# The row loop of SyncE in the first graph stage handed to GpSimd's gathers

**Profiler page.** One profiled execution on the slowest core, in us unless ns is written; L12 is line 12 of the kernel. 1 busy time (PEld: TensorE's weight loads), 2 busy tenths in 40 slices (PEclk: granted clock), 3 DMA queues, 4 the chain that ended last, 5 costly groups with the idle time before them and its releaser, 6 DMA issues. The chain is left out here.

```text
span 6592.9 us, 86521 instructions
## 1 busy us (share of the span) xinstructions
PE 3949.3 (60%) x20836; PEld 3263.0 (49%) x20836; DVE 1805.2 (27%) x6710; ACT 1083.7 (16%) x2322; POOL 3132.4 (48%) x3282
## 2 busy tenths in 40 slices
PE   2645545555555654555599417666666666666667
PEld 2545545545544544544588314444444444444446
DVE  5323323332332332333366401111111111111112
ACT  2000000000000100000156201111111111111112
POOL 5544454444544444445122445555555555555552
PEclk6666666666666666666699757787877777778778
DMA  5222222222222222222211323333333333333331
GB/s 156 80 77 74 79 84 73 76 77 71 85 76 75 79 76 82 74 75 82 61 55 48 114 77 90 88 94 88 90 91 90 91 89 92 90 91 89 92 90 45
DMA packets 252250, 544.96 MB, mean 83 GB/s; under 512 B 67245, under 2 KB 120880, under 8 KB 252054
## 3 DMA queue, kind: packets, MB, share of 16 engines
q0 software_dynamic: 153040, 424.00, 22.8%
q10 hardware_dynamic: 50316, 66.06, 3.0%
q1 hardware_dynamic: 48698, 53.01, 2.6%
HBM read 482.51 MB, written 60.30 MB: 82 GB/s over the span
## 5 line engine op out<-in xcount | busy, mean ns | idle before, releaser
L720 POOL DMA_INDIRECT ring<-xn,index x1564 | 1479.8, 946 | 1629.2 <-ACT index L733 1168.7
L1756 POOL DMA_INDIRECT ring<-table,index x1591 | 1519.2, 955 | 1275.2 <-ACT index L1772 820.3
L852 PE MATMUL bank<-spare,ring 128*128 128x64 f32 x6448 | 933.6, 311 | 629.8 <-issue 318.1
L852 PEld LDWEIGHTS bank<-spare,ring 128*128 128x128 f32 x6448 | 918.7, 229 | 615.5 <-issue 333.3
L1956 PE MATMUL bank<-ring,acc 128*32 128x264 f32 x3232 | 512.8, 596 | 570.1 <-issue 382.0
L1826 ACT ACTIVATE ework<-bank,bn 128x256 f32<-128x256 f32 x800 | 401.2, 561 | 1900.5 <-remote 1434.7
L867 PE MATMUL bank<-wblk,cells 128*128 128x128 f32 x1632 | 364.2, 380 | 423.5 <-issue 423.0
L1956 PEld LDWEIGHTS bank<-ring,acc 128*32 128x32 f32 x3232 | 186.5, 153 | 856.2 <-issue 724.4
L955 DVE TENSOR_TENSOR spare<-spare,bank 128x128 f32 x800 | 230.3, 288 | 1366.7 <-DMA ring<-in_edge_weight 704.8
L867 PEld LDWEIGHTS bank<-wblk,cells 128*128 128x128 f32 x1632 | 334.2, 291 | 502.3 <-issue 502.0
L743 ACT COPY spare<-bank 128x256 f32<-128x256 f32 x101 | 37.6, 372 | 2859.5 <-PE bank L867 2859.5
(11 more groups left out here) (274 smaller groups left out, 3168.2 us busy)
## 6 DMA issues: line engine op xcount, KB each, us to landing
ring<-table SPq DMA_DIRECT2D x3200, 1.0 KB
ring<-xn SPq DMA_DIRECT2D x3072, 1.0 KB
ring<-table,index POOLq DMA_INDIRECT x1591
ring<-xn,index POOLq DMA_INDIRECT x1588
sums<-acc ACTq DMA_DIRECT2D x101, 132.0 KB
sums<-spare ACTq DMA_DIRECT2D x101, 128.0 KB
acc<-sums ACTq DMA_DIRECT2D x25, 264.0 KB
table<-frow SPq DMA_DIRECT2D x24, 264.0 KB, 3.0
```

The costliest lines, as they stand in the source:

```text
L720: pool.indirect_dma_start(ring[:, m * BT + t, :], None, k.xn_d, bass.IndirectOffsetOnAxis(ap=index[m][:, t:t + 1], axis=0)).then_inc(got[m ...
L852: ins = pe.matmul(win[q][:, t, h * CELLS:(h + 1) * CELLS], ring[:, m * BT + q * QUAD + t, h * P:(h + 1) * P], onehot[:, q * QUAD + t, :], ...
L1756: pool.indirect_dma_start(ring[:, par * BT + t, :], None, k.table1_d, bass.IndirectOffsetOnAxis(ap=index[par][:, t:t + 1], axis=0)).then_i ...
```

**Old kernel.**

| what | value |
|---|---|
| median of 3 | 6586.91 us |
| profiled execution, its own time | 6594.74 us |
| its span | 6592.9 us |
| PE busy | 3949.3 us (60%) |
| POOL busy | 3132.4 us (48%) |
| POOL gathers of the first graph stage (line 720) | 1564, 1479.8 us, 946 ns each |
| PE matmuls of line 852 | 933.6 us busy, 629.8 us idle before them |
| SyncE's DMAs of single rows in that stage | 3072, 1.0 KB each |
| granted TensorE clock in that stage | about 0.6 of full speed |

**Task.**

```python
N, D, E = 6250, 256, 206250            # nodes, features, edges (sorted by dst)
x = x + L0_gnn(layernorm(x), L0_gnn_weight, src, dst, edge_type_8, edge_weight)
x = x + L0_ffn(layernorm(x), ...)      # 8 experts
x = x + L1_gnn(layernorm(x), edge_index, W, a_src, a_dst)
x = x + L1_ffn(layernorm(x), ...)      # 8 experts

def L0_gnn(h, weight, src, dst, rel, norm):      # the stage of the change
    msg = h[src] * norm[:, None]                 # gather of one row per edge
    agg = segment_sum(msg, rel * N + dst, 8 * N)
    return einsum('rnbi,rbio->nbo', agg.reshape(8, N, 8, 32), W)
```

**Modification.** In the first graph stage GpSimd gathers the last tile of every fourth batch as it does the others. SyncE's loop, its small buffer and its semaphores are removed, and TensorE's waits count the gather instead of the rows. The count that the second graph stage starts from (`had`) follows.

```diff
         @block.sync
         def _(sp):
-            def rows(n):
-                first = (BT * (4 * n + 3) + BT - 1) * P
-                sp.dma_start(sources[:], g["src"][cols(first, P)].rearrange("(a e) -> a e", a=1)).then_inc(src_read, 16)
-                sp.wait_ge(src_read, 16 * n)
-                past_waits(sp, k)
-                for c in range(0, P, BT):
-                    _, node = nc.values_load_multi_w_load_instructions(
-                        sources[0:1, c:c + BT], engines=[sp.engine], min_val=0, max_val=N - 1,
-                        skip_runtime_bounds_check_because="a source is a node's number")
-                    if c == 0:
-                        sp.wait_ge(summed, 4 * QUADS * n)
-                        past_waits(sp, k)
-                    for e in range(BT):
-                        sp.dma_start(ring[c + e:c + e + 1, 4 * BT - 1, :], k.xn_d[cols(node[e], 1), :]
-                                     ).then_inc(rowed, 16)
-            sp.sem_inc(rowed, 1)
             sp.wait_ge(x_zeroed, 1)
             sp.dma_start(x[AHEAD0:P, 0, :], g["x"][0:FIRST0, :]).then_inc(x_load, 16)
-            with sp.Fori(1, BATCHES // 4) as n:
-                rows(n)
...
-                by_sp = m == 3 and not first
-                for t in range(max(early, 0), tiles - by_sp):
+                for t in range(max(early, 0), tiles):
                     if t % QUAD == 0 and not first:
                         pool.wait_ge(summed, QUADS * b - 4 * QUADS + t // QUAD + 1)
...
-                if m == 3 and q == QUADS - 1:
-                    pe.wait_ge(got[m * QUADS + q], 16 * ((QUAD - 1) * n + QUAD))
-                    pe.wait_ge(rowed, 16 * P * n + 1)
-                else:
-                    pe.wait_ge(got[m * QUADS + q], 16 * QUAD * (n + 1))
+                pe.wait_ge(got[m * QUADS + q], 16 * QUAD * (n + 1))
...
-        k.had[4 * QUADS - 1] -= 16 * (BATCHES // 4 - 1)
```

More of the change, by code:

```diff
@@ L664, in gnn0 @@
         stored = a.sem("x1_stored")
-        sources, src_read, rowed = a.sb("sources0", [1, P], I32), a.sem("src_read0"), a.sem("rowed0")
         g_ready, g_based, g_dve, g_pe, g_fetched, g_turned, g_taken, g_kept = (
@@ L897, in batch @@
                         if t % QUAD == 0:
[L898 to L902, removed]
+                            pe.wait_ge(got[m * QUADS + t // QUAD], 16 * QUAD * (n + 1))
                         at = BT * b + t
```

**Effect.** Change in run time: -5.4%.

The changed kernel takes 6232.96 us (median of 8, 6226.47 to 6248.68) against 6595.58 us for the kernel before (median of 8 beside it). The ratio is 0.9458, 95% interval 0.9445 to 0.9471: 363 us faster. The forecast was 6350 us with a range of 6290 to 6420 us.

A forecast was written before the change was run, and what follows sets the result against it. SyncE's row copies were taken to bound the first graph stage, then the loop of TensorE, index copy and gathers. Between savings of 213 and 264 us it took 237 us, giving 6350 us, range 6290 to 6420 us.

The forecast's parts named there:

- SyncE's loop set the pace of the stage: First graph stage: SyncE's 128 single-row copies per four batches, 112 to 122 us plus pause, make a round 126.3 us.
- GpSimd had room for the gathers: First graph stage: GpSimd is not the limit; 63 gathers fill 79 us of a 126 us round.
- 1.25 us per round, 30 us in all: First graph stage: cost of GpSimd's one added gather per round, if all of it lies on the path, over 24 rounds.
- the price of an undisturbed batch: First graph stage: batches not meeting row copies take 29.0 us each, so four take 116.2 us, 117.4 with the added gather.
- can only help: DMA queues: SyncE's small transfers leaving them can only help; no size was given.
- The second count: TensorE's wait for row copies, 252.1 us in 2600 us: 294 us over 24 rounds, less 30 us of gathers, 264 us saved.
- the first: Count by round length in the first graph stage: 117.4 against 126.3 us, 8.9 us a round, 213 us saved in all.
- The rival that ended slower: First graph stage: added gathers hold TensorE up more; batches 32.5 us, round 130 us, kernel 6676 us; chance of slower 0.03.

The follow-up runs named there:

- the kernel with the small loop: Against the kernel with unwaited row copies, SyncE's loop became 1000 turns of two single-row copies, each turn waiting for both; 7176.75 us, ratio 1.0709.

**Why the prediction had the direction right and the size wrong.**

The main cause of the measured 363 us is that TensorE no longer waits for SyncE's single-row copies. Keeping SyncE's copies (for 16 tiles of the 24) but waiting for none of them, in a kernel where GpSimd does not gather those tiles either, gave 0.9614 of the time before, 254 us less. The rest, about 107 us, comes from the copies being gone: with neither copies nor the added gathers the ratio was 0.9452. The change gave 0.9458, the same within the interval. The split is rough: a run with 20 tiles copied and a long tail of SyncE, less that tail, puts the second part at 1.3% (85 us) instead of 1.6%.

- That SyncE's loop set the pace of the stage, 126.3 us per round of four batches, was right. A round now takes 110.4 us, and in 24 rounds of the old trace TensorE waited 442.4 us for the copies. The pause between two loops of SyncE is 5 to 14 us in that trace, not 3 to 11 as was said; the sum went by the starts, so nothing hangs on it.
- That GpSimd had room for the gathers was right, and the prediction then did not follow it to the end: it charged 1.25 us per round, 30 us in all, for the added one. GpSimd gathers three batches ahead, and the kernel with that gather left out was not measurably faster (0.9452 against 0.9458). At most some 20 of the 30 us can be real, and none is as likely.
- The step that failed is the price of an undisturbed batch. The prediction took three batches that do not meet the copies, 29.0 us each, and reckoned 116.2 us for four. SyncE was copying beside those as well. Without copies four batches take 110.4 us, 27.6 us each. That is 5.8 us per round, and with the 1.25 us of the gather 7.0 us of the 15.9 us measured were not forecast. Some 0.9 of the 5.8 us come from reading a single round: over 22 rounds those three batches took 28.8 us each. The rest is the slowing by the copies. Tested by itself, with copies that nobody waited for, it was 4.5 us per round (117.13 against 112.63 us, on one chip).
- The prediction did say that the transfers leaving the queues "can only help", but gave it no number. The range had no room for it, as its lower end lay only 60 us under the forecast.
- The second count, 252.1 us of waiting in 2600 us, was to be a check on the first. It was itself too small: the trace had put the wait of eight or so other rounds down to "issue". The whole wait is 442.4 us in 24 rounds, 18.4 us per round; read so, the same count would have said 412 us, more than the 363 measured. For the wait does not come off the time in full: with the copies unwaited for, 254 us came off. A likely reading of the timeline is that in the stretch that TensorE waited through, GpSimd gathered the next batch, and that TensorE makes slow progress in such a stretch in any case. TensorE's idle time fits that: it fell by 547 us before the matmuls that read the rows and rose by 189 us before those with the relation weights. No run tested that by itself. In the second count the two errors pulled in opposite directions. That it came near the first, 264 against 213 us, was chance, and both were low.
- The rival that ended slower, gathers that hold TensorE up more than the copies did, did not come about: batches that do not wait for the copies went from 29 to 27.6 us, not to 32.5 us.

One such stretch, in the trace of the kernel before: in the fourth batch of a round TensorE's matmuls resume at 1625.25 us, after SyncE's last copy was issued at about 1624.2 us. GpSimd's 16 gathers fill 19.7 of the 27.18 us that TensorE waited and end at 1619.25 us:

```profile
1599.55 0.94 POOL L720 DMA_INDIRECT ring<-xn,index  x1 [8.93 <-ACT index L733]
...
1618.30 0.95 POOL L720 DMA_INDIRECT ring<-xn,index  x1 [0.30 <-issue]
...
1625.25 3.67 PE L852 MATMUL bank<-spare,ring 128*128 128x64 f32 x16 [27.18 <-DMA ring<-xn]
```

**What to carry to other kernels.**

When the engine that sets the pace is taken out of a stage, the pace left over is not that of the stretches in which nobody waited for it: its work ran beside them too, and here they became 4% shorter (28.8 to 27.7 us). Look for a wait under the row of the releaser as well as under the row of the waiter, and distrust an "issue" whose longest piece is 20 us. Before charging for work that is moved to another engine, see how far ahead of its use that engine runs.

**What the runs showed of the hardware.**

While GpSimd's gathers run, both TensorE and SyncE advance slowly. Two stretches of the kernel before show it (us; busy time and instructions of PE, PEld, DVE, ACT, POOL; granted clock; DMA share; GB/s):

```profile
1520.00:1535.00 15.00, 3.17 (x9) 2.19 (x8) 2.04 (x8) 0.00 (x0) 9.76 (x11) 0.54 0.34 101
1535.00:1541.00 6.00, 5.66 (x38) 5.43 (x37) 4.01 (x16) 0.61 (x3) 0.00 (x0) 0.72 0.01 3
```

In 15 us with gathers TensorE did 9 matmuls, in 6 us without them 38. SyncE issued 6 row copies in the first stretch and 11 in the second:

```profile
1519.32 14.82 SPq L700 DMA_DIRECT2D ring<-xn  x6
```

```profile
1535.54 4.36 SPq L700 DMA_DIRECT2D ring<-xn  x11
```

The mean load of the DMA engines does not explain it: the copies' queue has 0.4% of the engines' time, and the DMA engines are busy for 34% of the stretch with gathers. A single DMA engine that is full for a time is not ruled out by that. The cost does not grow in step with the number of copies either: 64 and some 65 per round added 3.3 and 4.0 us per round, about 100 added 4.5 us, by one trace each. The Trainium skill (DMA: Bandwidth & Descriptors, "Issuing engines are not separate DMA queues") says that transfers issued by different engines interleave on the same 16 engines, and that starting them from several engines saves only the starting sequencer's time. These runs agree in that a second issuing engine brought no gain and took time from the others; here a gather of 128 rows took GpSimd 1.25 us from its start to the next one's, and 128 single rows took SyncE 112 to 155 us beside the gathers and 62 us once they were over.

The instruction queue's packets went away with the long loop (90 between 500 and 2800 us before, 1 after). The Trainium skill (Runtime: NRT & Kernel Launch, "Instruction fetch mechanics") gives most engines an instruction memory of 32 KiB and TensorE 128 KiB, filled ahead in blocks, and the traces agree in so far as only the kernels with the loop of 128 unrolled copies show more than one such packet there (90, 74 and 70). They were not needed for the cost: the kernel with the small loop and the one with 64 copies show none and were 4.0 and 3.3 us per round slower.

What it is that gathers and row copies take from TensorE and SyncE, so that single instructions come up to 2.5 us apart, no run here settles.
